# Patch pooling of a small vision transformer: pixel sums moved from GpSimd and VectorE into matmuls, with the image in two buffers

## What was changed

The image gets two buffers, `x_rows[0]` and `x_rows[1]`, used in turn, and the load of image b + 1 waits only for the pooling matmuls of image b - 1. A channel now lies on every sixth partition instead of on 16 adjacent ones. GpSimd adds the upper eight pixels of each patch row onto the lower eight in place, in two additions; the addition of eight to four and the sum on VectorE are gone. The pooling is eight matmuls for each channel group, one for each remaining pixel, all into one PSUM bank; the moving columns of one are 16 floats apart. The selection matrix fits the new rows and is built from the identity. The loop body holds two images. In GpSimd's order `0q0 0q1 1h 0q2 1y` becomes `0q0 1h 0q1 1y`, and VectorE's order loses `0q`.

```diff
-2r 2v 5r 5v 4r 4v 0q0 0q1 1h 0q2 1y 3x 3y
+2r 2v 5r 5v 4r 4v 0q0 1h 0q1 1y 3x 3y
...
-2t1 2t3 2t5 4t1 1s 4t3 1f 4t5 3l 5n 4b0 4b1 4b2 3g 4b3 4b4 4b5 5o 4k 2n 1w 0q 1z 0p 3w 2o 3z
+2t1 2t3 2t5 4t1 1s 4t3 1f 4t5 3l 5n 4b0 4b1 4b2 3g 4b3 4b4 4b5 5o 4k 2n 1w 1z 0p 3w 2o 3z
...
-        x_rows = sb("x_rows", [ROWS, 2 * TOK, PATCH])
-        x_half = sb("x_half", [ROWS, 2 * TOK, PATCH // 2])
-        x_quarter = sb("x_quarter", [ROWS, 2 * TOK, PATCH // 4])
-        row_sums = sb("row_sums", [ROWS, 2, TOK])
+        x_rows = [sb(f"x_rows{k}", [ROWS, 2, TOK, PATCH]) for k in range(2)]
...
-            def load_x(b):
+            def load_x(b, slot):
                 for c in range(CHAN):
-                    dst = x_rows[(c % CG) * PATCH:(c % CG + 1) * PATCH, (c // CG) * TOK:(c // CG + 1) * TOK, :]
-                    sp.dma_start(dst.rearrange("p (i j) w -> p i (j w)", i=GRID),
-                                 x_dram[b, c]).then_inc(x_loaded, 16)
+                    dst = x_rows[slot][c % CG:ROWS:CG, c // CG].rearrange("p (i j) w -> p i (j w)", i=GRID)
+                    sp.dma_start(dst, x_dram[b, c]).then_inc(x_loaded[slot], 16)
...
-            load_x(0)
+            load_x(0, 0)
+            load_x(1, 1)
...
-                if name == "0q":
-                    sp.wait_ge(x_halved, 2 * b)
-                    load_x(b)
+                if name == "0q" and not (isinstance(b, int) and b + 1 >= BATCH):
+                    sp.wait_ge(pooled_raw, b)
+                    load_x(b + 1, 1 - odd)
...
+            def add_halves(b, odd, c):
+                if c == 0:
+                    gp.wait_ge(x_loaded[odd], 96 * b + (96 if odd else 192))
                 h = PATCH // 2
+                nc.gpsimd.tensor_tensor(x_rows[odd][:, c, :, 0:h], x_rows[odd][:, c, :, 0:h], x_rows[odd][:, c, :, h:PATCH], ALU.add
+                                        ).then_inc(x_halved, 1)
...
-                    pe.wait_ge(rows_summed, b + 1)
+                    pe.wait_ge(x_halved, 2 * b + 2)
                     t_banks[1].take(pe, i, [(pooled_split, 1, 1, 0)])
                     for c in range(2):
-                        mm = nc.tensor.matmul(bank(T1)[:, 0:TOK], pool_sel[:, c], row_sums[:, c],
-                                              start=c == 0, stop=c == 1)
+                        for w in range(PATCH // 2):
+                            mm = nc.tensor.matmul(bank(T1)[:, 0:TOK], pool_sel[:, c], x_rows[odd][:, c, :, w],
+                                                  start=c == 0 and w == 0, stop=c == 1 and w == PATCH // 2 - 1)
                     mm.then_inc(pooled_raw, 1)
...
-            def sum_rows(b):
-
-                dve.wait_ge(x_quartered, b + 1)
-                dve.wait_ge(pooled_raw, b)
-                nc.vector.tensor_reduce(row_sums[:].rearrange("p c t -> p (c t)"), x_quarter[:], X, ALU.add
-                                        ).then_inc(rows_summed, 1)
```

More of the change, by code:

```diff
@@ L139, in build @@
         pool_sel = sb("pool_sel", [ROWS, 2, 128])
-        pool_one = sb("pool_one", [ROWS, 2, CHAN])
+        row_of = sb("row_of", [ROWS, CG])
         cw_row = sb("cw_row", [CHAN, EMBED])
@@ L240, in build @@
         zeroed = sem("zeroed")
-        x_loaded = sem("x_loaded")
+        x_loaded = [sem(f"x_loaded{k}") for k in range(2)]
         x_halved = sem("x_halved")
-        x_quartered = sem("x_quartered")
-        rows_summed = sem("rows_summed")
         pooled_raw = sem("pooled_raw")
@@ L326, in iterations, with emit @@
         def iterations(eng, order, steps, banks=()):
-            def emit(i, stages, pool):
+            def emit(i, stages, pool, odd):
                 for bank_ in banks:
@@ L334, in emit @@
                         if pool:
-                            steps(name, i, i + 1)
+                            steps(name, i, i + 1, 1 - odd)
                     elif int(name[0]) in stages:
-                        steps(name, i, i - int(name[0]) + 1)
+                        steps(name, i, i - int(name[0]) + 1, odd)
             for i in range(STAGES):
[L340 to L344, removed]
+                emit(i, range(1, i + 2), True, i % 2)
+            with eng.Fori(STAGES, BATCH - 3, 2) as i:
+                emit(i, range(1, STAGES + 1), True, STAGES % 2)
+                emit(i + 1, range(1, STAGES + 1), True, 1 - STAGES % 2)
+            for i in range(BATCH - 3, BATCH + STAGES - 1):
+                emit(i, range(max(1, i - BATCH + 2), STAGES + 1), i < BATCH - 1, i % 2)
         @block.sync
         def _(sp):
-            def load_x(b):
+            def load_x(b, slot):
                 for c in range(CHAN):
-                    dst = x_rows[(c % CG) * PATCH:(c % CG + 1) * PATCH, (c // CG) * TOK:(c // CG + 1) * TOK, :]
-                    sp.dma_start(dst.rearrange("p (i j) w -> p i (j w)", i=GRID),
-                                 x_dram[b, c]).then_inc(x_loaded, 16)
+                    dst = x_rows[slot][c % CG:ROWS:CG, c // CG].rearrange("p (i j) w -> p i (j w)", i=GRID)
+                    sp.dma_start(dst, x_dram[b, c]).then_inc(x_loaded[slot], 16)
             sp.dma_start(cw_row[:], cw).then_inc(nat_loaded[0], 16)
@@ L371, in _, with steps @@
             sp.dma_start(b_proj[:], bproj2.unsqueeze(0).to_broadcast([HALF, EMBED])).then_inc(nat_loaded[8], 16)
-            def steps(name, i, b):
-                if name == "0q":
-                    sp.wait_ge(x_halved, 2 * b)
-                    load_x(b)
+            def steps(name, i, b, odd):
+                if name == "0q" and not (isinstance(b, int) and b + 1 >= BATCH):
+                    sp.wait_ge(pooled_raw, b)
+                    load_x(b + 1, 1 - odd)
                 if name == "5o":
@@ L387, in _ @@
             nc.gpsimd.memset(ident[:], 0.0).then_inc(setup_pool, 1)
-            nc.gpsimd.memset(pool_one[:], 1.0).then_inc(setup_pool, 1)
             nc.gpsimd.memset(lower[:], 1.0).then_inc(setup_pool, 1)
-            gp.wait_ge(setup_pool, 3)
+            gp.wait_ge(setup_pool, 2)
             nc.gpsimd.affine_select(out=ident[:], in_=ident[:], compare_op=ALU.not_equal, fill=1.0, base=0,
                                     pattern=[[-1, 128]], channel_multiplier=1).then_inc(ident_ready, 1)
-            nc.gpsimd.affine_select(out=pool_one[:], in_=pool_one[:], compare_op=ALU.is_ge, fill=0.0, base=0,
-                                    pattern=[[PATCH * CG, 2], [-PATCH, CHAN]], channel_multiplier=1
-                                    ).then_inc(setup_pool, 1)
             nc.gpsimd.affine_select(out=lower[:], in_=lower[:], compare_op=ALU.is_gt, fill=0.0, base=0,
@@ L402, in _, with steps @@
                 nc.gpsimd.memset(ap[:], 0.0).then_inc(pool_filled, 1)
[L403 to L408, removed]
-                h = PATCH // 2
[L411 to L424, removed]
+            def add_halves(b, odd, c):
+                if c == 0:
+                    gp.wait_ge(x_loaded[odd], 96 * b + (96 if odd else 192))
+                h = PATCH // 2
+                nc.gpsimd.tensor_tensor(x_rows[odd][:, c, :, 0:h], x_rows[odd][:, c, :, 0:h], x_rows[odd][:, c, :, h:PATCH], ALU.add
+                                        ).then_inc(x_halved, 1)
+            def steps(name, i, b, odd):
                 k, part = int(name[0]) // 3, name[1]
@@ L471, in steps @@
                                             ALU.mult).then_inc(scaled, 1)
+                if name[:2] == "0q":
+                    add_halves(b, odd, int(name[2]))
                 if part == "y":
@@ L478, in steps @@
                                                 ).then_inc(lo_ready[k], 1)
[L479 to L483, removed]
+            for c in range(2):
+                add_halves(0, 0, c)
             gp.wait_ge(zeroed, 1)
@@ L615, in _ @@
             pe.wait_ge(zeroed, 1)
-            pe.wait_ge(masks_ready, 2)
+            pe.wait_ge(masks_ready, 1)
             pe.wait_ge(nat_loaded[8], 64)
@@ L785, in steps @@
                     mm.then_inc(projected[k], 1)
-            steps("0p", -1, 0)
+            steps("0p", -1, 0, 0)
             iterations(pe, "pe", steps, t_banks + s_pairs + a_banks)
@@ L810, in _ @@
             nc.vector.tensor_copy(ident16[:], ident[:]).then_inc(zeroed, 1)
-            dve.wait_ge(masks_ready, 2)
-            n = fills[0]
+            dve.wait_ge(masks_ready, 1)
+            n = fills[0] + 1
+            nc.vector.tensor_reduce(row_of[:], ident[0:ROWS, 0:ROWS].rearrange("p (k c) -> p c k", c=CG), X, ALU.add
+                                    ).then_inc(setup_vec, 1)
+            dve.wait_ge(setup_vec, n)
             for r, _ in POOL_SLOTS:
-                nc.vector.tensor_copy(pool_sel[:, :, r:r + CHAN], pool_one[:])
+                for c in range(2):
+                    nc.vector.tensor_copy(pool_sel[:, c, r + CG * c:r + CG * c + CG], row_of[:])
                 nc.vector.tensor_copy(cw_slots[:, r:r + CHAN], ident[0:CHAN, 0:CHAN])
@@ L988, in norm_factors, with steps @@
                 links.end()
-            sum_rows(0)
```

(4 more changed lines are left out.)

## The computation

```python
pooled = x.reshape(B, C, 14, 16, 14, 16).sum(axis=(3, 5))      # (64, 12, 14, 14)
h = einsum('bcij,ce->bije', pooled, channel_weights)            # (64, 196, 192)
h = h + attention(layernorm(h), qkv_weight, proj_weight)
h = h + ffn(layernorm(h), W_qkv, b_qkv, W_gate, b_gate, A, B_lora, W_proj, b_proj)
```

## Baseline

| | |
|---|---|
| time, median of 3 (range) | 3320.54 us (3320.42 to 3323.59) |
| the profiled execution: span | 3336.4 us |
| mean granted TensorE clock | 0.809 of full |
| busy: VectorE / TensorE / ScalarE / GpSimd | 2743.7 / 2461.6 / 1546.6 / 1372.2 us |
| chain that ended last | VectorE 47%, TensorE 42%, issue 8% |
| `x_half` folds on GpSimd (L416) | 128 of 3507 ns, 446.2 us busy |
| `x_quarter` folds on GpSimd (L421) | 64 of 3517 ns, 225.1 us busy |
| GpSimd idle for the image before L416 | 421.7 us |
| the two subtractions of the second norm (L1029) | 128 of 2350 ns, 295.8 us busy |
| shortest / median of the first norm operation (L965) | 154 / 2738 ns |

### One profiled run, no edit

One profiled execution on the slowest core, in us unless ns is written; L12 is line 12 of the kernel. 1 busy time (PEld: TensorE's weight loads), 2 busy tenths in 40 slices (PEclk: granted clock), 3 DMA queues, 4 the chain that ended last, 5 costly groups with the idle time before them and its releaser, 6 DMA issues.

```text
span 3336.4 us, 69712 instructions
## 1 busy us (share of the span) xinstructions
PE 2461.6 (74%) x23734; PEld 1884.7 (56%) x23734; DVE 2743.7 (82%) x5193; ACT 1546.6 (46%) x2689; POOL 1372.2 (41%) x972
## 2 busy tenths in 40 slices
PE   2587777877877877777777777777768778767786
PEld 1465555655655655555555555556556556556565
DVE  7788888888888888888888888888888888888874
ACT  0354544544544445445445445445445444454453
POOL 3543444434434344334434344344343443443321
PEclk9787887887877878878878778878778878878798
DMA  8643543543534535535435435435445345345200
GB/s 101 65 56 36 61 52 40 61 48 44 61 46 47 61 37 55 58 36 60 58 34 61 51 41 61 50 42 61 47 45 61 43 49 61 39 53 59 34 6 6
DMA packets 204400, 165.94 MB, mean 50 GB/s; under 512 B 18006, under 2 KB 204366, under 8 KB 204366
## 3 DMA queue, kind: packets, MB, share of 16 engines
q1 hardware_dynamic: 204366, 165.49, 43.9%
HBM read 155.81 MB, written 9.63 MB: 50 GB/s over the span
## 4 chain that ended last, share of the span: by engine, by line
DVE 47%; PE 42%; issue 8%; POOL 1%; DVEq 1%; DMA 0%; ACT 0%; SPq 0%; POOLq 0%; ACTq 0%
DVE x L1029 9%; PE psum L728 8%; PE psum L632 8%; PE psum L654 5%; PE psum L669 5%; DVE split L909 5%; DVE gap L968 5%; DVE gap L965 4%; PE psum L731 4%; DVE split L907 4%; PE psum L709 3%; DVE qk_rest L898 2%; DVE smax L1064 2%; DVE gap L966 2%; PE psum L699 2%
## 5 line engine op out<-in xcount | busy, mean ns | idle before, releaser
L498 ACT ACTIVATE probs<-psum 98x784 f32<-98x784 f32 x768 | 609.7, 838 | 423.9 <-PE psum L654 423.9
L477 POOL TENSOR_TENSOR split<-qk_rest,split 98x384 bf16<-98x384 f32 x256 | 235.1, 938 | 1277.4 <-DVE split L900 1277.4
L654 PE MATMUL psum<-heads 128*98 128x196 bf16 x4608 | 645.7, 279 | 42.0 <-ACT probs L498 26.2
L632 PE MATMUL psum<-ident,split 98*128 98x98 bf16 x6144 | 454.9, 239 | 232.9 <-DVE heads L915 222.8
L416 POOL TENSOR_TENSOR x_half<-x_rows 96x1568 f32<-96x1568 f32 x128 | 446.2, 3507 | 421.7 <-DMA x_rows<-in_x_dram 421.7
L654 PEld LDWEIGHTS psum<-heads 128*98 128x98 bf16 x4608 | 468.7, 141 | 231.0 <-issue 108.9
L632 PEld LDWEIGHTS psum<-ident,split 98*128 98x128 bf16 x6144 | 407.4, 117 | 295.3 <-DVE heads L915 235.7
L1064 DVE TENSOR_REDUCE smax<-psum 98x4 f32<-98x784 f32 x384 | 360.4, 966 | 129.8 <-PE psum L654 129.7
L510 ACT COPY heads<-psum 128x784 bf16<-128x784 bf16 x384 | 315.6, 822 | 325.3 <-PE psum L632 325.3
L915 DVE COPY heads<-psum 128x784 bf16<-128x784 bf16 x384 | 216.5, 564 | 276.5 <-PE psum L632 272.1
L669 PE MATMUL psum<-probs,values 128*32 128x196 f32 x6144 | 403.9, 389 | 1.1 <-ACT probs L498 1.1
(11 more groups left out here) (145 smaller groups left out, 4132.8 us busy)
## 6 DMA issues: line engine op xcount, KB each, us to landing
x_rows<-in_x_dram SPq DMA_DIRECT2D x768, 196.0 KB, 10.2
out_dram<-result SPq DMA_DIRECT2D x64, 147.0 KB
heads<-n_L_attn_qkv_weight_dram SPq DMA_DIRECT2D x1, 432.0 KB, 4.0
heads<-in_L_ffn_W_qkv_dram SPq DMA_DIRECT2D x1, 432.0 KB, 6.4
nat_b<-in_L_ffn_B_lora_dram SPq DMA_DIRECT2D x6, 48.0 KB, 4.4
nat_proj<-_L_attn_proj_weight_dram SPq DMA_DIRECT2D x1, 144.0 KB, 4.1
nat_proj<-in_L_ffn_W_proj_dram SPq DMA_DIRECT2D x1, 144.0 KB, 4.7
nat_a<-in_L_ffn_A_dram SPq DMA_DIRECT2D x1, 96.0 KB, 6.4
```

What stands on the lines that cost most here:

```text
L477: nc.gpsimd.tensor_tensor(slots[:, rows, at], rest[:, rows], slots[:, rows, 1], ALU.subtract).then_inc(lo_ready[k], 1)
L498: nc.scalar.activation(probs[k][0:HALF, g % 2, 2 * (p % 2):2 * (p % 2) + 2, :], src, ACT.Exp, scale=SCALE).then_inc(exped[k], 1)
L632: mm = nc.tensor.transpose(to[:, at:at + HALF], split[k][:, 1 - a, s, 2 * u + h, :], ident16[0:HALF, 0:HALF])
L654: mm = nc.tensor.matmul(bank(S0 + 2 * (p % 2) + h)[0:HALF, s * TOK:s * TOK + TOK], hd[:, lhs, s * HALF:s * HALF + HALF], hd[:, 1 - lhs, :] ...
```

## Timing with the edit

The kernel now needs 7.3% more time.

The changed kernel takes 3565.77 us (median of four runs, 3562.14 to 3571.44) against 3322.07 us before (median of four, 3320.42 to 3330.44): 1.073 times as long, 95% interval 1.0706 to 1.0755. The profiled execution has a span of 3569.5 us and a mean granted TensorE clock of 0.827.

The account below looks back on a forecast made before the run. VectorE was taken as the path, waiting on in-order TensorE at the pooling. 4.8 - 6.0 = -1.2 us an image, times 62 is -75 us; the start may give back some 10 us: 3250 us, range 3130 to 3500.

Parts of the forecast that it names:

- the price of the pooling matmuls: Pooling on TensorE: 32 records instead of four take 5.4 us instead of 0.68, adding 4.8 us an image to the path.
- a read at half the rate: Pooling's strided columns: 10.9 us, net +4.2 us an image, about 3580 us; chance of a slower kernel 0.34.
- The place of the cost: Pooling matmuls end a stretch of never idle TensorE, VectorE right behind: the added 4.8 us falls on the path.
- The removed row sum: VectorE's row sum, 1.77 us: removing it gives nothing back, because VectorE would only wait longer for TensorE.
- The gain: Normalisation on VectorE: two operations of 2.98 and 3.52 us lose their stalls beside GpSimd additions, saving about 6.0 us an image.
- The two subtractions: Normalisation on VectorE: their 4.80 us stay, since the second half addition takes the removed quarter addition's place.
- the earlier image: Image load: with two buffers the image is there about 6.5 us earlier, so the first half addition runs during VectorE's PSUM copies.
- a gain in the clock without a price: TensorE's clock: less idle TensorE may gain a little clock; no size given.

## Looking back

### Why the prediction was wrong

The forecast was 3250 us, faster; the kernel took 3565.77 us, against 3322.07 us before.

The step that failed is the price of the pooling matmuls. It took 32 records at the pace of the four before, 0.17 us each, 5.4 us an image, on the condition that columns 64 bytes apart are read as fast as adjacent ones. They are not: the 32 records took 10.60 us, 0.331 us each. This is the main cause of the slowdown, and it is shown: with the columns adjacent and all else the same, the 32 records took 5.32 us and the kernel 3173.38 us, against 3318.78 us for the kernel before. The forecast named a read at half the rate as the strongest way to the other side, with 10.9 us and about 3580 us; that is what happened, and it deserved more than the chance it got, since no row of the trace before had a strided moving operand to set against it.

It is neither the number of weight loads nor the clock: the run with adjacent columns has the same weight loads, and the strided records held 0.331 us at the granted clock of 1.00 and at 0.50 alike. The distance at which the slow pace sets in was measured inside one kernel, at a granted clock of 1.00: eight records took 1.39 us with columns two floats (8 bytes) apart, 2.77 us at four floats (16 bytes), and 1.33 us adjacent. What in the chip halves the pace there, no run here shows. The Trainium skill, "SBUF — State Buffer", section "Door 1: The DMA port swizzle", says that SBUF is read in lines of 16 bytes and that two hits on a line are needed for full rate. The measured distances agree with that. The same section of the Trainium skill says that a stride is free up to four floats. Here four floats apart took twice the 1.33 us of adjacent columns, and the measurement decides.

The place of the cost was right. TensorE is busy without a gap into the pooling and VectorE waits right behind it, 10.5 us an image after the change, so all of the 9.9 us (10.60 - 0.68) fell on the path. The removed row sum of 1.77 us gave nothing back there, as forecast: VectorE was waiting for TensorE at the pooled copy before (20.8 us in all), and still was with only two pooling matmuls (48.1 us).

The gain was right in mechanism and size. The forecast said 6.0 us an image, from two four-element VectorE operations that were held up for as long as a GpSimd addition; in the step shown they went from 2.98 and 3.52 us to 0.15 and 0.16 us. Which of the four operations of that form is held up varies from image to image; together they fell from 383 to 40 us, 5.5 us for each of 62 images. With only two pooling matmuls an image the kernel took 2945.29 us against 3318.78 us, 5.9 us a step. The two subtractions kept their 4.8 us, as forecast, because the moved addition meets them there. The forecast gave the earlier image to the second buffer alone; the median time from an image load's issue to its landing also fell, from 10.2 to 4.2 us for one channel, in the kernel that places the rows anew as well. How much of the gain the new placing would have brought with one buffer was not tried.

One term was missing from the sum, the clock behind slow matmuls, but it did not decide the outcome. TensorE's granted clock fell to 0.5 within the strided columns, 4.3 us into them in the step shown, and stayed there. The projection behind them took 2.82 us, and VectorE reached its next copy of the attention heads out of PSUM 9.2 us after the pooling (1565.19 to 1574.41), against 8.3 us in the run with adjacent columns (1526.75 to 1535.02) and in the kernel before (1556.97 to 1565.23). Between the two patterns the sum closes with it: (10.60 - 5.32) + 0.95 = 6.2 us an image, beside the 392 us / 64 = 6.1 us that the distance of the columns cost. Against the kernel before, the sum without it, 9.9 - 5.9 = 4.0 us an image, already lies above the 3.6 us that a step grew. So something gave back about as much elsewhere, and the runs do not separate what; the mean granted clock of the whole kernel rose from 0.809 to 0.827. That the 3580 us named for a read at half the rate came so close to 3565.77 us is in part luck, because that sum held neither of the two.

Had the columns been read at full rate, the forecast would have been too high: 3173 us against 3250. The 4.6 us of extra matmuls cost only 3.6 us an image (228 us / 64), while the mean granted clock rose to 0.921, from 0.863 with two matmuls and 0.809 in the kernel before. The forecast had named a gain in the clock without a price; that the clock gave back this 1 us is likely, but no run shows it apart.

### What to carry to other kernels

A matmul's price from a row of the trace holds for the address pattern of that row: f32 moving columns that lie 16 bytes or more apart took twice as long here, and a sum over a strided axis in matmuls should be laid out so that the columns of one matmul are adjacent, or priced at half rate. Such a layout with the right sums was not built here. Where a step of the sum rests on a pattern that no row of the trace has, the forecast should be split over both prices instead of taking the good one as the likeliest. When a ladder of variants is timed in one kernel, look at the granted clock of each group and put a control of known pace beside it: without one, 8 bytes looked as slow as 64.

### What the runs showed of the hardware

- Eight f32 records of 196 moving columns took 1.33 us adjacent, 1.39 us at 8 bytes apart, 2.77 us at 16, 2.83 us at 32 (the clock fell in its last part) and 2.65 us at 64.
- The pace of columns 64 bytes apart did not depend on the granted clock: 0.331 us a record at 1.00 and at 0.50.
- The granted clock fell from 1.00 to 0.50 in the middle of strided matmuls that the trace shows as busy without a gap, in 62 of 64 images, while 5.3 us of matmuls on adjacent columns kept it at 1.00. A busy row is thus no proof of a full clock. The Trainium skill, "TensorE: Matmul & The Clock Gate", section "What's actually happening", lets the clock fall after idle time. Here it fell with no idle time in the records.
